# Inverse roots by logarithm and exponential, a split last output sum, and another bank for low-place distances

**Trace summary.** One profiled execution on the slowest core, in us unless ns is written; L12 is line 12 of the kernel. 1 busy time (PEld: TensorE's weight loads), 2 busy tenths in 40 slices (PEclk: granted clock), 3 DMA queues, 4 the chain that ended last, 5 costly groups with the idle time before them and its releaser, 6 DMA issues.

```text
span 1186.4 us, 22748 instructions; the slowest of 8 cores (1181.6 to 1186.4 us)
## 1 busy us (share of the span) xinstructions
PE 1030.5 (87%) x7326; PEld 821.0 (69%) x7326; DVE 1012.0 (85%) x3366; ACT 759.1 (64%) x1776; POOL 864.2 (73%) x1160
## 2 busy tenths in 40 slices
PE   2558899998999899999999899989999998988873
PEld 2446677776778677777778677867777776866752
DVE  2878899998999899999999899989999898576448
ACT  1365775876767775876587685776597667864111
POOL 0025789788887889787978888788978798879400
PEclk9566899999999999999999999999999999999977
DMA  9310101011010101010101101010101010111431
GB/s 297 123 47 1 37 21 47 26 35 29 18 55 2 47 19 47 26 43 22 46 27 23 43 9 50 15 43 22 43 26 43 22 35 25 21 34 37 147 117 35
DMA packets 80983, 53.53 MB, mean 45 GB/s; under 512 B 51808, under 2 KB 77536, under 8 KB 80224
## 3 DMA queue, kind: packets, MB, share of 16 engines
q1 hardware_dynamic: 80864, 52.08, 15.4%
HBM read 41.77 MB, written 10.29 MB: 44 GB/s over the span
## 4 chain that ended last, share of the span: by engine, by line
PE 36%; DVE 26%; POOL 16%; ACT 14%; issue 6%; DMA 1%; DVEq 0%; SPq 0%; POOLq 0%; ACTq 0%
PE ps_a L1750 10%; PE ps_h L1750 9%; PE ps_f L1750 7%; PE ps_u L1750 6%; POOL t_dvk L801 4%; POOL t_dvk L807 4%; POOL zr L776 4%; DVE ring L1727 3%; PE ps_s L1750 3%; DVE t_kk L1710 3%; DVE ps_u L1716 2%; POOL zr L769 2%; ACT L1065 2%; ACT gh L1065 2%; DVE scores L1287 1%
## 5 line engine op out<-in xcount | busy, mean ns | idle before, releaser
L801 POOL TENSOR_TENSOR t_dvk<-ring,decay 128x384 f32<-128x384 f32 x256 | 231.8, 905 | 133.6 <-DVE ring L1727 133.6
L1750 PE MATMUL ps_u<-t_kk,cst 128*128 128x384 f32 x512 | 228.5, 529 | 56.0 <-DVE t_kk L1710 54.9
L1716 DVE TENSOR_TENSOR ps_u<-ps_u,behind 128x384 f32<-128x384 f32 x256 | 143.4, 560 | 80.3 <-PE ps_u L1750 79.9
L776 POOL TENSOR_TENSOR zr<-ring,r_t 128x256 f32<-128x256 f32 x252 | 193.1, 781 | 0.0
L807 POOL TENSOR_TENSOR t_dvk<-t_dvk,vk 128x128 f32<-128x128 f32 x256 | 174.9, 683 | 24.8 <-POOL t_dvk L801 0.9
L1750 PE MATMUL ps_f<-zr,cst 128*128 128x192 f32 x1024 | 186.7, 330 | 2.2 <-DVE zr L1482 2.2
L1750 PEld LDWEIGHTS ps_f<-zr,cst 128*128 128x128 f32 x1024 | 169.8, 191 | 15.8 <-issue 3.4
L908 ACT ACTIVATE oh_a<-iota_e,neg_hi 80x128 f16<-80x128 f16 x512 | 161.9, 387 | 0.0
L1750 PEld LDWEIGHTS ps_u<-t_kk,cst 128*128 128x128 f32 x512 | 86.4, 194 | 101.5 <-DVE t_kk L1710 90.4
L1727 DVE TENSOR_TENSOR ring<-ps_u,t_dvk 128x384 f32<-128x384 f32 x256 | 140.9, 551 | 7.7 <-DVE ps_u L1716 0.9
L1750 PEld LDWEIGHTS ps_h<-xh,wdown 128*128 128x128 f32 x1024 | 135.2, 208 | 16.4 <-ACT gh L1065 4.9
(11 more groups left out here) (285 smaller groups left out, 1966.5 us busy)
## 6 DMA issues: line engine op xcount, KB each, us to landing
vk<-v_scratch SPq DMA_DIRECT2D x128, 128.0 KB
x_in<-in_x SPq DMA_DIRECT2D x16, 256.0 KB, 2.9
wdown<-in_down SPq DMA_DIRECT2D x1, 4096.0 KB, 25.4
wup<-in_up SPq DMA_DIRECT2D x1, 4096.0 KB, 36.8
wdown<-kept SPq DMA_DIRECT2D x3, 960.0 KB, 10.4
cst<-in_params SPq DMA_DIRECT2D x1, 2651.5 KB, 11.6
kept_v<-xxx SPq DMA_DIRECT2D x16, 128.0 KB, 1.9
kept<-yr SPq DMA_DIRECT2D x30, 64.0 KB, 2.0
```

Of the source, the lines that this page charges most:

```text
L776: i = gp.tensor_tensor(v(zr, base + (kind - 1) * ZK, (STEPS, OWN), (OT, N), (1, STEPS)), states(STEPS * q, m * HW + (kind - 1) * OWN * N, ...
L801: gp.tensor_tensor(v(t_dvk, 0, *STATE), state_after(j - 1), of_step(decay[turn.par], j), ALU.mult).then_inc(s_pd, 1)
L1716: ve.tensor_tensor(v(ps_u, 0, *STATE), v(ps_u, 0, *STATE), of_step(behind[par], j), ALU.mult).then_inc(s_ub, 1)
L1750: return te.matmul(o, lhs, rhs, start=first, stop=last)
```

**Timings so far.**

| what | before |
|---|---|
| time, median of 3 runs | 1191.16 us |
| time of the profiled execution | 1188.23 us |
| its span on the slowest core | 1186.4 us |
| TensorE busy with matmuls | 1030.5 us (87%) |
| VectorE busy | 1012.0 us (85%) |
| ScalarE busy | 759.1 us (64%) |
| GpSimd busy | 864.2 us (73%) |
| last state of the scan written, by the timeline | 1114.16 us |
| table loads of ScalarE at L1013 (exponential), L1014 (logarithm) | 15 and 16, each 1.28 us |

**Task.**

```python
# per layer: x is (4, 2048, 256); 16 heads of 16 channels
xn = layernorm(x)
# recurrent attention: projections give r, w, k, v, kk, b, gate g
def step(S, inp):                      # one step for each of 2048 tokens
    r_, w_, k_, v_, kk_, b_ = inp
    sab = einsum('bhvk,bhk->bhv', S, kk_)
    S = S * exp(w_)[:, :, None, :] + sab[..., None] * b_[:, :, None, :] + v_[..., None] * k_[:, :, None, :]
    y = einsum('bhvk,bhk->bhv', S, r_)
    return S, y
_, y = lax.scan(step, S0, (rh, wh, kh, vh, kkh, bh))
mu = y.mean(-1); var = ((y - mu) ** 2).mean(-1)      # over the 16 channels of a head
yn = (y - mu) / sqrt(var + 0.00064) * ln_w + ln_b
s = ((yn + bonus) * g) @ output.T
# experts: 16384 experts, top 10 in each of 8 heads, from 64 x 64 key pairs
s1 = q1 @ K1.T; s2 = q2 @ K2.T                        # top_k of each, then of the sums
expert_idx = i1 * 64 + i2                             # a high and a low place
h = gelu(x . W_down[expert_idx]) * softmax(vals)      # x is xn here
ffn = sum over the chosen of h * W_up[expert_idx]
out = x + s * silu(ffn)
```

**Modification.** At the end ScalarE computes the logarithm of the variance and then the exponential of minus a half times it, where it computed the root and VectorE the reciprocal. In the last round the output sums of the third and fourth quarter of the steps, one group of matmuls before, are two groups of half the width, the third quarter's at slot 15 and the fourth's at slot 17. Low-place chunks 3 to 5 go to the bank `ps_f` of the output sums in place of `ps_a0`: they wait until that bank was emptied, the next output sums wait for them, and the waits between them and the high-place quarters go. The second high-place quarter is issued one slot place earlier, and the parts of the index sums (`CODES_AT`) later. The function `follows` decides whether a high-place quarter takes one matmul (a correction of what stands in the bank) or two (anew); low-place chunks in the same bank between two quarters force two.

```diff
@@ -84,7 +84,7 @@
 PAIRS_AT = {"first_eight": ((11, 0), (13, 0)), "strike_out": ((11, 1), (13, 1)),
             "next_eight": ((19, 0), (22, 1)), "next_places": ((22, 0), (22, 2))}
 PLACES_AT = ((22, 1), (24, 0))
-CODES_AT = {"match": ((24, 0), (25, 1)), "pick": ((24, 0), (26, 0)), "sum": ((25, 0), (26, 0))}
+CODES_AT = {"match": ((24, 0), (26, 0)), "pick": ((25, 0), (26, 0)), "sum": ((25, 1), (26, 1))}
 INDEX_AT = 7
 PAIR_UP_AT = {8: ((False, (0, 1)),), 9: ((False, (2, 3, 4)), (True, (0,))), 10: ((True, (1, 2)),), 21: ((True, (3, 4)),)}
 DIFF_AT = 24
@@ -98,7 +98,7 @@
 HIGH_ON_ACT = (0, 1, 2, 6)
 HIGH_AT = (-3, -2, -2, -1, -1, 0, 0, 1, 1, 2, 3, 3, 18, 19, 19, 20)
 FAR_CHUNKS = (3, 4, 5)
-DISTANCES_AT = ((10, 1), (12, 0), (12, 1), (13, 1), (14, 0), (14, 1), (15, 0), (15, 1),
+DISTANCES_AT = ((10, 1), (11, 1), (12, 1), (13, 1), (14, 0), (14, 1), (15, 0), (15, 1),
                 (16, 1), (17, 0), (17, 1), (18, 0))
 PARTS = 4
 LOW_AT = (-4, 0, 3, 9, 11, 13, 18, 19)
@@ -112,9 +112,11 @@
 TIMES_EARLY = (5, 8, 16, 18, 21)
 AHEAD_FROM, AHEAD = 4, 3
 
+THIRD, FOURTH = 2, 3
+
 Y_AT = ({14: (0, 6), 15: (0, 4), 16: (0, 2), 18: (0, 4), 19: (1, 3), 21: (1, 6), 23: (1, 7)},
         {16: (0, 5), 17: (0, 4), 18: (0, 3), 19: (0, 4), 21: (1, 7), 23: (1, 9)},
-        {12: (0, 5), 13: (0, 5), 14: (0, 6), 17: (1, 16)})
+        {12: (0, 5), 13: (0, 5), 14: (0, 6), 15: (THIRD, 16), 17: (FOURTH, 16)})
 
 NORM_AT = (7, 12)
 ROOT_AT = (7, 14)
@@ -562,7 +564,7 @@
 
         def low_bank(k):
 
-            return ps_s[1] if k < 3 else ps_a0 if k < 6 else ps_h
+            return ps_s[1] if k < 3 else ps_f if k < 6 else ps_h
 
         def distance_bank(k):
 
@@ -1097,10 +1099,14 @@
                 act.wait_ge(s_e_c, c + 1)
                 sc.activation(ysq[c][:, :], yc[c][:, :], ACT.Square).then_inc(s_e_sq, 1)
 
-            def roots(c):
+            def logarithms(c):
 
                 act.wait_ge(s_e_vp, c + 1)
-                sc.activation(ysq[c][:, :], part_banks[c][1][:, :], ACT.Sqrt, bias=gn_eps[:, :]).then_inc(s_e_rs, 1)
+                sc.activation(ysq[c][:, :], part_banks[c][1][:, :], ACT.Ln, bias=gn_eps[:, :]).then_inc(s_e_rs, 1)
+
+            def inverse_roots(c):
+                act.wait_ge(s_e_rs, c + 1)
+                sc.activation(ysq[c][:, :], ysq[c][:, :], ACT.Exp, scale=-0.5).then_inc(s_e_rc, 1)
 
             def scale_and_shift(c):
                 act.wait_ge(s_e_n, c + 1)
@@ -1109,7 +1115,7 @@
                     i = sc.activation(y, y, ACT.Identity, bias=c_("lnb", m, (1, 1)), scale=c_("lnw", m, (1, 1)))
                 i.then_inc(s_e_l, 1)
 
-            for stage in (squares, roots, scale_and_shift):
+            for stage in (squares, logarithms, inverse_roots, scale_and_shift):
                 for c in EP:
                     stage(c)
 
@@ -1551,8 +1557,6 @@
 
             def times_root(c):
 
-                dve.wait_ge(s_e_rs, c + 1)
-                ve.reciprocal(ysq[c][:, :], ysq[c][:, :]).then_inc(s_e_rc, 1)
                 dve.wait_ge(s_e_rc, c + 1)
                 ve.tensor_tensor(all_of(c), all_of(c), ysq[c][:, :], ALU.mult).then_inc(s_e_n, 1)
 
@@ -1901,8 +1905,8 @@
                     pe.wait_ge(s_sel, u + 1)
                     need(pe, s_g, NCH * u)
                 if k == 3:
-                    pe.wait_ge(s_c3, 2 * u + 2)
-                if k >= 4:
+                    need(pe, s_yr, 2 * u)
+                if k >= 6:
                     need(pe, s_taken, len(DISTANCES_AT) * u + sum(at < (LOW_AT[k], 1) for at in DISTANCES_AT))
                 if k == 6:
                     pe.wait_ge(s_gelu, 8 * u + 8)
@@ -1922,7 +1926,8 @@
                 if k == 5 and part == 0:
                     pe.wait_ge(s_gelu, 8 * u + 8)
                 need(pe, s_taken, len(DISTANCES_AT) * u + quarter)
-                need(pe, s_low_taken, NCH * u + sum(at < DISTANCES_AT[quarter][0] + DISTANCES_AT[quarter][1] for at in LOW_AT))
+                if distance_bank(k) is ps_h:
+                    need(pe, s_low_taken, NCH * u + sum(at < DISTANCES_AT[quarter][0] + DISTANCES_AT[quarter][1] for at in LOW_AT))
                 o = v(distance_bank(k), 0, (1, 512), n=SEL)
                 if follows(quarter):
                     i = te.matmul(o, hif16[:, :], v(change16, k * CH + 4 * part, (1, 4), (0, P)), start=False, stop=True,
@@ -1994,17 +1999,23 @@
 
                 if pair == 0 and rows[0] == 0:
                     need(pe, s_yr, r)
+                    if r % 2 == 0:
+                        pe.wait_ge(s_low_taken, NCH * (r // 2) + 6)
+                if pair in (THIRD, FOURTH):
+                    at, width, quarter = pair * SS, SS, pair
+                else:
+                    at, width, quarter = pair * 2 * SS, 2 * SS, 2 * pair + 1
                 if rows[0] == 0:
-                    last = r == rounds - 1 and pair == 1
+                    last = pair == FOURTH
                     for m in range(HALVES):
-                        pe.wait_ge(s_z[m], QUARTERS * r + 2 * pair + 2 - last)
+                        pe.wait_ge(s_z[m], QUARTERS * r + quarter + 1 - last)
                     if last:
                         pe.wait_ge(s_last_k, HALVES)
                         pe.wait_ge(s_last_z, HALVES)
                 for row in rows:
-                    i = mm(v(ps_f, pair * 2 * SS, (OT, HALVES * KINDS), (1, 2 * SS)), c_("spread", N - 1 - row, (1, P)),
-                           v(zr, row * OT + pair * 2 * SS, (ZK, HALVES * KINDS), (1, 2 * SS)), row == 0, row == N - 1)
-                if rows[-1] == N - 1:
+                    i = mm(v(ps_f, at, (OT, HALVES * KINDS), (1, width)), c_("spread", N - 1 - row, (1, P)),
+                           v(zr, row * OT + at, (ZK, HALVES * KINDS), (1, width)), row == 0, row == N - 1)
+                if rows[-1] == N - 1 and pair != THIRD:
                     i.then_inc(s_y, 1)
 
             def rows_at(r, at):
```

**Predicted.** The prediction took VectorE to bound the end after the scan, and the scan's recurrence to wait also for VectorE. Its sum was 1191.2 - 9.4 (end) - 0.5 (clock) - 5 (scan) = 1176 us, between 1168 and 1183.

**Outcome.** Faster: a run takes 3.3% less time than it did.

The changed kernel takes 1153.75 us (median of four runs, 1151.18 to 1155.82), against 1191.16 us before. The ratio is 0.9665, with a 95% interval of 0.9592 to 0.9738. It is faster by 3.3% (the interval reaches from 2.6% to 4.1%), about 37 us. A few executions, of any kernel, ran some per cent slower on one or both dies of the chip; the ratios leave them out, and they move no median given here by more than 0.3 us.

The account below looks back on a forecast made before the run.

Parts of the forecast that it names:

- Only about a third comes through: 5 us: Scan: of TensorE's 15.5 us of waits for ScalarE and 3 us of saved matmuls, about a third, 5 us, is gained.
- The later index sums: Scan, on VectorE: with the output sums' wait for low-place distances, they might stop the recurrence by 2 us a tile.
- The loss on the other side: Scan: waiting output sums and later index sums stop the recurrence 16 us in eight tiles, giving about 1192 us.
- The end: After the scan: reciprocals leave VectorE, a table load and four exponentials come, and output matmuls start 9.4 us earlier.
- a higher clock in the output matmuls: After the scan: a shorter TensorE pause might speed the first output group, up to 2 us more, counted as 0.5 us.
- The split last output sums: Last round: each half takes some 3.7 us, the tail ends about where it did, counted as zero.

**Why the prediction was wrong.**

The forecast was 1176 us, within 1168 to 1183. The kernel took 1153.75 us. The direction was right, and the size was not: 15 us were forecast and 37 us came. Times of stretches are below the mean of the eight cores for all eight tiles together, and half clock means that TensorE's granted clock is at 0.5, the lower of its two levels.

**The main cause of the outcome.** The largest part of the gain, 18.0 of 37 us, is the new bank of the low-place distances. In the kernel before TensorE, which works in a fixed order, stood in slots 12 and 14 of every tile for ScalarE to read a bank that ScalarE came to late, behind two table loads; and around the first of these pauses, in 39 of 64 tiles, its granted clock fell to 0.5 for 3.4 us. In a tile of core 7 that was over 16 matmuls that the next step of the recurrence had to wait for, and these took 3.38 us instead of 1.95. With the bank change alone the kernel took 1173.46 us, 18.0 us less, and slots 10 to 15 of the eight tiles shrank from 201.8 to 182.5 us. With needless matmuls put into the pause of the kernel before, and every wait left as it was, no half clock was left in the same slots (16.6 us before), and they shrank by 7.8 us: this is the clock's part, 0.47 us for each microsecond. With the old waits put back beside the new bank, the changed kernel took 1163.12 us; 10.4 us came back there. Of these, by the same rate, 2.8 us go to 6.0 us of half clock and 7.6 us to the waits themselves, which is an estimate. The rest, 19.2 - 7.8 - 7.6 = 3.8 us, is by that an estimate for the two matmuls a tile that are saved (16 of about 0.22 us make 3.5 us). No run had the saved matmuls alone.

**"Only about a third comes through: 5 us" was the step that failed.** The forecast took, for the new bank, the 15.5 us that TensorE had waited for ScalarE and 3 us of saved matmuls, and passed on a third, since the recurrence also waits for VectorE (a third of these 18.5 us would be 6.2 and not 5). In this stretch it waits for TensorE: in one tile of core 7, VectorE was busy 0.43 us of 2 and waited 2.06 us for TensorE's matmul of the step. So, by the estimates above, the waits came through by half (7.6 of 15.5 us) and the matmuls about wholly, and the clock, which the forecast left out for the scan, added as much again as the waits. The stretch gave 19.2 us and not 5. The page's row of the clock hid it, as it showed 9 in every slice from the sixth on but the last two; windows of half a microsecond show the 3.4 us at 0.5.

**The later index sums were taken for a risk, and were a gain.** The forecast named them only as something that might stop the recurrence. With them back at their old slots the changed kernel took 1160.96 us, 7.2 us more, and slots 24 to 31 held 32.1 us of half clock instead of 15.0. When six needless matmuls filled TensorE's pause there, the index sums still at their old slots, the time was 1152.01 us. So the later index sums gain mostly by letting the clock fall less often. Whether VectorE's work in that step costs something beside it stays open: the filling took away 24.3 us of half clock and made the slots 8.4 us shorter, 0.35 us for each, and at this rate the 17.1 us of half clock between old and new slots are worth 6.0 of the 8.2 us that these slots differ by; at the 0.47 us of slots 10 to 15 they are worth 8.0. Against the kernel before, slots 24 to 31 gave 6.5 us, since the new bank alone made them 1.4 us longer.

**The loss on the other side did not come as a whole.** The forecast's strongest way to no gain was that the output sums, which now wait for the low-place distances in their bank, stop the recurrence, together with the later index sums, by 2 us a tile. With the bank change alone slot 15 is 0.8 us a tile longer, as against 2 us feared, and slots 13 and 14 together are 2.7 us shorter.

**The end was sized rightly, but for the clock.** The forecast worked out 9.4 us from four reciprocals of 3.35 us, one more table load of 1.28 us and four exponentials. The stretch from the first table load of the end to the first output matmul went from 19.4 to 9.7 us. With root and reciprocal put back in the changed kernel it is 19.4 us again, what follows the scan is 10.0 us longer, and the kernel took 1163.49 us, 9.7 us more. The 0.5 us counted for a higher clock in the output matmuls did not come: they took 3.78 us after a pause of 17.5 us and 3.78 us after one of 7.8. The Trainium skill, on its page "ScalarE: Activation LUTs" (section "What ACT_TABLE_LOAD costs"), puts a load at about 1283 ns for every set; by that, the trace agrees, with 1.28 us.

**The split last output sums gave a little, and not zero.** Each half took 3.71 us, as forecast (3.7 us), and core 7 won 0.5 us. On cores 1, 3 and 4 of the kernel before, though, the undivided sums took 7.1 us and not 5.44, since the clock fell around the wait for VectorE ahead of them, as on core 1:

```profile
1115.34 7.12 PE L1750 MATMUL ps_f<-zr,cst 128*128 128x192 f32 x32 [2.17 <-DVE zr L1482]
...
1116.00:1118.00 2.00, 2.00 (x8) 2.00 (x7) 0.46 (x2) 0.00 (x0) 0.00 (x0) 0.50 0.00 0
```

In the changed kernel, with matmuls in that wait, both halves took 3.71 us on all eight cores, and those three cores won about 2 us. From the last step's mark to the end of the sums it was 8.9 us before and is 7.8 us, so 1.1 us go to the split. The whole part after the scan was 73.1 us before and 71.8 us in the changed kernel with its roots back, 1.3 us less, but among the kernels that end like the changed one this part differs by 1.4 us, from 60.5 to 61.9.

The parts are 19.2 us in slots 10 to 15, 6.5 in slots 24 to 31, 10.0 for the roots and 1.3 for the rest of the end, together 37.0 us, of 37.4 us between the two medians. They add up because they are cut from the same traces; which part of the change each belongs to is what the runs above show.

**What to carry to other kernels.**

Where TensorE is nearly always busy, price a short pause by what its granted clock does in the microseconds after it, read in windows of half a microsecond; the page's tenths hide it. Here one microsecond at half clock cost 0.47 us of time in slots 10 to 15, where the step waited for TensorE. To tell the clock's share from the wait's, fill the pause with needless matmuls into an idle bank and leave every wait as it is; if that alone makes the kernel faster, reorder the work so that real matmuls stand there. A bank that an engine with table loads must empty is best not shared with work that stands ahead of the critical matmul.

**What the runs showed of the hardware.**

- In slots 12 and 13 of one tile of the kernel before (core 7), TensorE's granted clock fell to 0.5 though in the four microseconds before the engine never stood idle longer than 1.31 us at a time. It was busy 0.69 us of the 2 us from 914 us, 0.76 us of the one from 916 and 0.54 us of the one from 917, and the fall came at about 918.2 us. In the same slots of the changed kernel it was busy 1.48 us of the 2 us from 890 and 1.43 us of the next 2, and the clock stayed at 1.0.
- In that tile the half clock lasted 3.4 us, with TensorE busy all the while, and then the clock was 1.0 again. At each of the 39 falls in slots 12 and 13, over the eight cores, it lasted as long.
- A microsecond of half clock cost 0.47 us (7.8 us for 16.6) in slots 10 to 15 and, if nothing else in the index sums' slots counted, 0.48 us (8.2 us for 17.1) in slots 24 to 31. The Trainium skill, on its page "TensorE: Matmul & The Clock Gate" (section "HAM oscillation — how this bites in real kernels"), reckons the extra time as the throttled time multiplied by one minus the ratio of the clocks, which is one half here. By that rule, these two stretches agree. Between the kernel with the index sums back and the one that has that pause filled it was less: 8.4 us for 24.3 us, or 0.35, the cost of the needless matmuls included.
- Whether the clock falls at one and the same pause differs from tile to tile and from core to core: on core 7 of the kernel before it fell in slot 12 or 13 in seven of eight tiles, for 23.9 us, and on the mean of the eight cores for 16.6 us.
